# Weight sums on another engine, and a reordered entry of the down stage

### What does this kernel compute?

```python
xn = _layernorm(x)                                   # x: (4, 512, 1024) f32
qkv = einsum('bsc,cf->bsf', xn, Wqkv) + bqkv         # three parts of 256
attn = softmax(q @ k.T / sqrt(256))
attn_out = (attn @ v) @ Wo + bo
xf = xn / 128.0
gate, up = xf @ w_gate.T, xf @ w_up.T                # 2752 inner features, ternary weights
inter_q = trunc(clip(silu(gate) * up * 128, -128, 127))
down = inter_q @ w_down.T
ffn_out = trunc(clip(down * 128, -128, 127))
out = x + attn_out + ffn_out
```

### What was edited?

The four weight sums of a tile are made by VectorE instead of GpSimd, spread over its second half of the tile. The down weights get a buffer of their own (`down_in`), so that the load of the second down tile is issued early. Activations come back in another order, and the first down tile takes its products in three groups in that order. The errors and low parts of the first down tile are spread out on VectorE and ScalarE. Where TensorE branches on the flag for the half tile and the down tiles, the body without low products now stands first. A pool for DMA descriptors in SBUF is made smaller.

```diff
+        down_in = sb("down_in", [P, DN + DT * P], F32)
-        dn_in = sums0.bitcast(F32)[:, 0:DN]
-        wo_in = sums0.bitcast(F32)[:, DN:DN + DT * P]
+        dn_in = down_in[:, 0:DN]
+        wo_in = down_in[:, DN:DN + DT * P]
-        OTHER = 2 * DN + 2 * DT * P
+        OTHER = 0
...
+            load_down(1)
+
             sp.wait_ge(spilled[0], 16 * (SPILLED // 2))
             sp.wait_ge(spilled[1], 16 * (SPILLED - SPILLED // 2))
-            sp.wait_ge(lo_sum_ok, 2 * IT + 2)
-            bring_back(0, act_q[:, FREE_SLOT:HALF_SLOT, :], 1, 4)
-
             sp.wait_ge(up0_ready, UNITS - 1)
             bring_back(1, in_xn(0), 4, 8)
             bring_back(2, in_xn(1), 8, 12)
 
+            sp.wait_ge(lo_sum_ok, 2 * IT + 2)
+            bring_back(0, act_q[:, FREE_SLOT:HALF_SLOT, :], 1, 4)
+
+            sp.wait_ge(up0_ready, UNITS)
+            bring_back(3, in_xn(2), 12, 16)
+            bring_back(4, in_xn(3), 16, 20)
...
-            load_down(1)
-
-            sp.wait_ge(up0_ready, UNITS)
-            bring_back(3, in_xn(2), 12, 16)
-            bring_back(4, in_xn(3), 16, 20)
... (GpSimd)
-                if 1 <= n <= NI:
-                    weight_sums(n, n % 2)
... (TensorE)
-                with pe.If_ne(low_reg, 0):
+                with pe.If_eq(low_reg, 0):
+                    body(False)
+                with pe.Else():
                     body(True)
-                with pe.Else():
-                    body(False)
...
-            BEFORE = KEPT + list(range(4, 12))
-            AFTER = list(range(12, 20))
+            ORDERS = [[NI - 1, NI] + list(range(4, 12)), [1, 2, 3] + list(range(12, 16)), list(range(16, 20))]
+            ALL_TILES = ORDERS[0] + ORDERS[1] + ORDERS[2]
...
                     for c in range(B):
-                        whole_tiles(c, low, AFTER, False, True, 1 if c == B - 1 else None).then_inc(dn_ready, 1)
+                        whole_tiles(c, low, ORDERS[1], False, False)
+                    for c in range(B):
+                        whole_tiles(c, low, ORDERS[2], False, True, 1 if c == B - 1 else None).then_inc(dn_ready, 1)
... (VectorE)
+            def weight_sum(n, par, i):
...
+                if i == 0:
+                    dve.wait_ge(off_ok, 2 * n)
+                    nc.vector.tensor_tensor(made(0), w(1, 0), w(1, 1), ALU.add).then_inc(s_step, 1)
...
                 gate_1(n, 0, par)
                 if prepare:
                     off_grid(n + 1, 1 - par)
+                    weight_sum(n + 1, 1 - par, 0)
+                    weight_sum(n + 1, 1 - par, 2)
+                else:
+                    wo_error(0, 0, first_wo)
+                    dn_error(0, 0, 0, first_pieces)
                 gate_0(n, 1, par)
                 if prepare:
                     gu_error(n + 1, 1 - par, 0)
-                else:
-                    dn_errors(0, 0, first_pieces, first_wo)
+                    weight_sum(n + 1, 1 - par, 1)
                 up_1(n, 0, par)
                 inter_1(n, 0, par)
                 if prepare:
+                    weight_sum(n + 1, 1 - par, 3)
                     gu_error(n + 1, 1 - par, 1)
+                else:
+                    dn_error(0, 0, 1, first_pieces)
... (ScalarE)
-                else:
-                    dn_low(0, 0, [1], first_pieces)
...
             copy_part3(NI, 1, 1)
             silu_1(NI, 1, 1)
+            dn_low(0, 0, [1], first_pieces)
...
-    nc = bacc.Bacc("TRN2", target_bir_lowering=False, num_devices=1)
+    nc = bacc.Bacc("TRN2", target_bir_lowering=False, num_devices=1, dynamic_dma_scratch_size=2048)
```

More of the change, by code:

```diff
@@ L314, in spill_tile, with load_down @@
                              act_q[:, slot, :]).then_inc(spilled[slot], 16)
+            def load_down(h):
+                if not (isinstance(h, int) and h == 1):
+                    sp.wait_ge(lo_sum_ok, 2 * h + 2 * IT)
+                sp.dma_start(dn_in, w_down[bass.ds(h, 1)].rearrange("a p n -> p (a n)")).then_inc(dn_in_ok, 16)
+                sp.dma_start(wo_in, w_o[bass.ds(h, 1)].rearrange("a p d c -> p (a d c)")).then_inc(wo_in_ok, 16)
             def bring_back(i, dst, lo, hi):
@@ L449, in token_sums @@
                 pool.wait_ge(t_step, base + 16)
[L451 to L465, removed]
             pool.wait_ge(xhi_ok, 2 * TT)
@@ L883, in first_jobs @@
                         pe.wait_ge(q_ok, B * NI + (c + 2))
-                        whole_tiles(c, low, BEFORE, True, False)
+                        whole_tiles(c, low, ORDERS[0], True, False)
                         if low:
@@ L887, in first_jobs @@
                         half_tiles(c, dn_hi, not low, False)
-                        whole_tiles(c + 1, low, BEFORE, False, False)
+                        whole_tiles(c + 1, low, ORDERS[0], False, False)
                         if c == 0:
@@ L897, in jobs @@
                         bank_free(c)
-                        whole_tiles(c, low, BEFORE + AFTER, True, False)
+                        whole_tiles(c, low, ALL_TILES, True, False)
                         bank_free(c + 1)
@@ L903, in jobs @@
                         project(c, par).then_inc(dn_ready, 1)
-                        whole_tiles(c + 1, low, BEFORE + AFTER, False, True)
+                        whole_tiles(c + 1, low, ALL_TILES, False, True)
                         project(c + 1, par, h + 1 if c + 1 == B - 1 and not last else None).then_inc(dn_ready, 1)
@@ L1000, in off_grid, with w, made @@
                                             ALU.subtract).then_inc(off_ok, 1)
+            def weight_sum(n, par, i):
+                def w(g, half):
+                    return gu_hi[:, par, g, half * HK:(half + 1) * HK, :].rearrange("p k c -> p (k c)")
+                def made(i):
+                    return gu_s[:, par, i, :, :].rearrange("p k c -> p (k c)")
+                if i == 0:
+                    dve.wait_ge(off_ok, 2 * n)
+                    nc.vector.tensor_tensor(made(0), w(1, 0), w(1, 1), ALU.add).then_inc(s_step, 1)
+                elif i == 2:
+                    dve.wait_ge(off_ok, 2 * n)
+                    nc.vector.tensor_tensor(made(2), w(1, 0), w(0, 0), ALU.subtract).then_inc(s_step, 1)
+                elif i == 1:
+                    dve.wait_ge(s_step, 4 * n - 3)
+                    nc.vector.tensor_tensor(made(1), made(0), w(0, 0), ALU.subtract).then_inc(s_step, 1)
+                else:
+                    dve.wait_ge(s_step, 4 * n - 1)
+                    nc.vector.tensor_tensor(made(3), w(0, 1), made(1), ALU.subtract).then_inc(s_step, 1)
             def gu_error(n, par, g):
@@ L1175, in _ @@
             off_grid(1, 1)
+            for i in (0, 2, 1, 3):
+                weight_sum(1, 1, i)
             for g in range(2):
@@ L1317, in dn_scales, with wo_error, dn_error @@
                 block_scales(h + (QKV + IT), 1 - par, par, False, DN_VALUE, 1.0 / W_UNIT, value_unit[:, 2:3])
-            def dn_errors(h, par, places=pieces, wo=wo_in):
+            def wo_error(h, par, wo=wo_in):
                 part_error(3 * h + (2 * (QKV + IT) + 1), wo_parts[par][:, 0, :], unit[:, par, 1:2], wo)
-                for g, (w, lo, hi) in enumerate(places):
-                    part_error(3 * h + (2 * (QKV + IT) + g + 2), dn_hi[par][:, lo:hi, :].rearrange("p i c -> p (i c)"),
-                               unit[:, par, 0:1], w)
+            def dn_error(h, par, g, places=pieces):
+                w, lo, hi = places[g]
+                part_error(3 * h + (2 * (QKV + IT) + g + 2), dn_hi[par][:, lo:hi, :].rearrange("p i c -> p (i c)"),
+                           unit[:, par, 0:1], w)
             tile_b(1, 1, first=True)
@@ L1367, in tile_c @@
                 if last < 2:
-                    dn_errors(h + 1, 1 - par)
+                    wo_error(h + 1, 1 - par)
+                    for g in range(2):
+                        dn_error(h + 1, 1 - par, g)
                 dve.wait_ge(xf_in_ok[par], loads)
```

### What does the profiler show before the change?

The page is one execution under the profiler, slowest core; times in us unless marked ns, Lnnn a source line. Parts: engine busy times, 40 slices in busy tenths (PEclk is TensorE's granted clock), DMA queues, the critical chain, the costliest instruction groups (busy, mean ns, idle before and its releaser), DMA issues.

```text
span 1036.2 us, 14072 instructions
## 1 busy us (share of the span) xinstructions
PE 970.9 (94%) x4696; PEld 463.2 (45%) x4696; DVE 782.6 (76%) x1361; ACT 581.5 (56%) x852; POOL 223.8 (22%) x216
## 2 busy tenths in 40 slices
PE   7999999998999999999999999999999689999997
PEld 5557475643444444444443444444444233444443
DVE  7877864676778777777877777787877559888875
ACT  4543527565666555656655666666556455555551
POOL 0059930202222222211222222222220000000000
PEclk8999999999999999999999999999999889999999
DMA  7020201111111111111111111011130594444421
GB/s 264 28 82 2 81 0 61 42 42 42 61 35 48 61 61 61 61 61 61 49 52 61 61 61 61 36 45 61 61 116 6 230 368 153 144 152 142 142 92 41
DMA packets 18311, 85.15 MB, mean 82 GB/s; under 512 B 2272, under 2 KB 3552, under 8 KB 12512
## 3 DMA queue, kind: packets, MB, share of 16 engines
q1 hardware_dynamic: 18272, 84.62, 22.5%
HBM read 65.21 MB, written 18.35 MB: 81 GB/s over the span
## 4 chain that ended last, share of the span: by engine, by line
PE 53%; DVE 15%; issue 14%; ACT 13%; DMA 2%; POOL 1%; ACTq 0%; SPq 0%; DVEq 0%; POOLq 0%
PE ps L695 19%; PE ps L868 12%; DVE gu_in L1004 7%; ACT gu_w L1488 4%; PE ps L843 4%; PE ps L526 2%; PE ps L574 2%; PE ps L528 2%; PE ps L530 2%; DMA tx<-w_down 2%; PE ps L553 2%; DVE work L1225 1%; ACT work L1566 1%; PE ps L539 1%; PE ps L543 1%
## 5 line engine op out<-in xcount | busy, mean ns | idle before, releaser
L695 PE MATMUL ps<-xn,gu_w 128*128 128x512 f16 x1680 | 388.6, 383 | 38.3 <-POOL has_lo L403 18.8
L695 PEld LDWEIGHTS ps<-xn,gu_w 128*128 128x128 f16 x1680 | 164.5, 98 | 247.6 <-POOL has_lo L403 28.6
L1566 ACT ACTIVATE work<-work 128x512 f32<-128x512 f32 (+1 forms) x88 | 55.1, 627 | 140.0 <-DVE work L1225 100.7
L1004 DVE SCALAR_TENSOR_TENSOR gu_in<-gu_w,unit,gu_in 128x1024 f32<-128x1024 f16 x42 | 89.3, 2128 | 0.0
L1195 DVE SCALAR_TENSOR_TENSOR work<-work 128x512 f16<-128x512 f32 (+1 forms) x120 | 83.1, 692 | 4.2
L399 POOL PARTITION_ALL_REDUCE gmax<-wmax x33 | 13.7, 415 | 335.7 <-DVE wmax L932 235.8
L695 PE MATMUL ps<-xn,gu_s 128*128 128x512 f16 x336 | 79.4, 379 | 0.0
L695 PE MATMUL ps<-tx,gu_s 128*128 128x512 f16 x336 | 76.1, 379 | 0.4 <-DVE work L1202 0.4
L1188 DVE TENSOR_SCALAR work<-work 128x512 f32<-128x512 f32 (+1 forms) x120 | 51.6, 430 | 31.1 <-ACT work L1566 29.8
L1493 ACT ACTIVATE gu_w<-gu_in,to_unit_n 128x1024 f16<-128x1024 f32 x42 | 48.2, 1148 | 44.4 <-DVE gu_in L1004 44.4
L1202 DVE TENSOR_TENSOR work<-ps,work 128x512 f32<-128x512 f32 x42 | 29.1, 692 | 48.0 <-ACT work L1605 47.9
(11 more groups left out here) (185 smaller groups left out, 1774.7 us busy)
## 6 DMA issues: line engine op xcount, KB each, us to landing
gu_in<-w_gu SPq DMA_DIRECT2D x21, 1024.0 KB, 4.8
tx<-w_down SPq DMA_DIRECT2D x7, 1408.0 KB, 7.1
spill<-act_q SPq DMA_DIRECT2D x19, 512.0 KB, 2.6
xn<-spill SPq DMA_DIRECT2D x4, 2048.0 KB, 15.2
tx<-x_feat SPq DMA_DIRECT2D x8, 1024.0 KB, 5.8
gu_in<-x_tok SPq DMA_DIRECT2D x8, 512.0 KB, 3.9
gu_w<-x_tok SPq DMA_DIRECT2D x8, 512.0 KB, 6.5
out<-tx SPq DMA_DIRECT2D x16, 256.0 KB, 2.7
```

What stands on the lines that cost most here:

```text
L695: mm = nc.tensor.matmul(ps[:, bank, :], w[k], x[k][part], start=(start and k == 0 and part == 0), stop=(k == HK - 1 and part == 1), skip_g ...
L1004: nc.vector.scalar_tensor_tensor(gu_in[:, g, :], flat_hi(par, g), unit[:, par, g:g + 1], gu_in[:, g, :], ALU.mult, ALU.subtract).then_inc( ...
L1566: nc.scalar.activation(mag[r, buf, :], src, ACT.Abs, scale=scale).then_inc(mag_ok, 1)
```

### How long did it take before?

| what | before |
|---|---|
| time, median of 3 runs | 1036.79 us (1036.33 to 1038.95) |
| the profiled execution's own time | 1038.08 us |
| its span | 1036.2 us |
| TensorE matmul busy | 970.9 us (94%) |
| VectorE busy | 782.6 us (76%) |
| ScalarE busy | 581.5 us (56%) |
| GpSimd busy | 223.8 us (22%) |
| mean granted clock of TensorE | 0.984 |

### Faster or slower?

New time over old: 0.949, so faster.

The changed kernel takes 985.12 us (median of four runs, 984.3 to 985.41), against 1037.41 us for the kernel before on the same chips: a ratio of 0.949, 95% interval 0.948 to 0.951, 52 us less. The profiled execution took 985.41 us, its span is 983.6 us.

A forecast was written before the change was run, and what follows sets the result against it. TensorE was taken as the limit in the gate and up stage. Of at most 33 us idle there, less 4 for VectorE, 29 were counted, plus 7 at the down entry: 1036.8 - 29 - 7 = 1001 us, range 992 to 1014.

The forecast's parts named there:

- The late flag: Gate and up stage: TensorE waits for has_lo 20 times, 18.8 us in all; sums on VectorE bring it some 3 us early.
- the 0.7 us gap behind it: TensorE's idling at register loads and branch behind the flag wait, 14.2 us in all, expected to vanish too.
- that is at most 33 us: Gate and up stage: ceiling of the gain, TensorE's idle time from the flag waits and the gaps behind them.
- The 4 us taken off for VectorE: Gate and up stage: VectorE's four added operations per tile precede sums TensorE soon needs, cutting the gain to 29 us.
- The way to the other side: Additions at 0.7 us delay VectorE 2.8 us per tile, error operation stays long: 1041 us; slower given 0.03.
- 7 us predicted: Down stage entry: 7 of 9 us waited are saved, from 5.3 us for gate sum and 3.7 us for activations.
- the prediction said 7: Down stage entry: loads start about 7 us earlier, since they no longer wait for the flag sum.
- The zero term for the branch order: TensorE's branch: the jump over the low-part body costs the same at either end, so nothing is counted.

### Why was the prediction wrong: the waits were right, their price was not?

The changed kernel takes 985 us where 1001 us and a range of 992 to 1014 were predicted: 52 us less instead of 36. The gain comes in the main from moving the four weight sums from GpSimd to VectorE. It brings the flag in time and, at once, shortens the row of VectorE's work that TensorE waits for next. The prediction counted the first and took the second for a small cost, and it priced the waits too low.

**The late flag held, as a cause with a second one right behind it.** The prediction said that GpSimd's flag came late for no reason of data, because the engine had just made the weight sums, and that moving them to VectorE would remove TensorE's wait and the 0.7 us gap behind it. With only the sums moved the kernel took 996.5 us instead of 1037.2, 41 of the 52 us; with only the sums moved back it took 1022.7. In the trace before, the reduction started some 5.9 us behind the last weight sum in tile after tile and 3.5 us behind the ScalarE sum that it reduces; after, it starts 0.1 us behind that sum. With a single addition of one column put ahead of the reduction, the 6 us were there again and the kernel took 1076.5 us. So it is GpSimd's change from an addition to the reduction that makes the flag late, whatever the size. The Trainium skill, GPSIMD Engine Reference, section 2.1, says that the first call of a freshly loaded kernel on GpSimd pays a load of about 6 us (5.95 us measured there) that shows as no instruction. The trace agrees in size, with 5.7 to 6.4 us put down to "issue" in the loop; here it is paid in every one of the tiles, with MODIFY_POOL_CONFIG instructions at each change, and not only once.

The second cause is VectorE's gate sum, an addition that TensorE needs for the third product after the flag. In a tile of the kernel before (start us, us, engine, line):

```profile
693.51 4.91 PE L695 MATMUL ps<-xn,gu_w 128*128 128x512 f16 x22
...
699.21 0.39 PE L695 MATMUL ps<-xn,gu_w 128*128 128x512 f16 x1 [0.78 <-POOL has_lo L403]
699.33 0.69 DVE L1207 TENSOR_TENSOR work<-ps,work 128x512 f32<-128x512 f32 x1 [0.21 <-ACT work L1609]
...
700.34 2.12 PE L695 MATMUL ps<-xn,gu_w 128*128 128x512 f16 x9 [0.75 <-issue]
```

The 25th product of this row needs the gate sum. Without a pause it would start at 693.51 + 24 x 0.216 = 698.69 us; it starts at 700.56, 1.9 us late. The gate sum ends at 700.02, so it alone would have held TensorE until about 700.08. With the flag in time and the gate sum where it was, the tile would have gained about 0.5 of the 1.9 us (an estimate; over the 20 tiles, some 10 of the 41 us). The rest of the gain is VectorE's: from the operation that TensorE's products release to the end of the gate sum its row takes 18.4 us before (681.63 to 700.02) and 17.2 us after (649.31 to 666.55). No run brought the flag in time and left VectorE's row as it was, so this split stays an estimate. But neither half is enough: with the flag in time and every sum made twice on VectorE the kernel took 1023.1 us, as much as with the sums on GpSimd and all else changed (1022.7).

**The step that failed: "that is at most 33 us".** I took the idle time in the list of waits as the ceiling of the gate and up stage. The stage gave 40.9 us. Two things are not in that list.
- Ends of products are modelled, at 0.38 us, while products start 0.216 us apart. Each gap therefore hides 0.16 us. With two gaps in each of 20 tiles that is 6.6 us: the pauses were 39.6 us and not 33.
- Behind the longest waits the clock fell. The granted clock over the 12 us behind the wait of 3.5 us and over the 12 us around one of 1.2 us, in the kernel before, as busy times of engines, clock, DMA share and GB/s:

```profile
252.00:264.00 12.00, 11.29 (x45) 4.80 (x45) 6.46 (x9) 2.95 (x5) 0.45 (x1) 0.86 0.15 63
552.00:564.00 12.00, 10.07 (x39) 3.94 (x38) 6.93 (x13) 7.18 (x11) 0.37 (x1) 0.86 0.24 87
```

0.86 of full speed over 12 us costs 1.7 us each, 3.4 us in all; in the kernel after, the whole stage is at 1.00. The first of them, cut into 4 us pieces, shows 0.61 right behind the wait. From the 43.0 us go 2.1 us of short pauses for the gate sum that the changed kernel has, and 40.9 are left.

**The 4 us taken off for VectorE: right in sign, 2.1 us in size.** The sums took 0.42 us each, 1.7 us in a tile. The two error operations fell from 2.17 to 1.28 us, 1.8 us in a tile. The one paid for the other. That the whole row still became 1.2 us shorter is also a matter of place. Two of the sums stand where VectorE had waited for ScalarE before:

```profile
687.51 0.69 DVE L1202 TENSOR_TENSOR work<-ps,work 128x512 f32<-128x512 f32 x1 [0.67 <-ACT work L1605]
```

What a longer row costs was shown by making every sum twice: 1.7 us more on VectorE in a tile cost 38 us in all, TensorE waiting 1.7 us in each tile for the gate sum. The way to the other side that the prediction named, sums at 0.7 us and error operations as long as before, was thus a real one; at that price half of it would have cost about 19 us (an estimate). The error operations were slow because of GpSimd's additions beside them. With the additions gone all 42 took 1.28 us, with the sums alone moved as well; and in the kernel before, the first of these two started ahead of the additions, the second ran beside them:

```profile
238.04 1.27 DVE L1004 SCALAR_TENSOR_TENSOR gu_in<-gu_w,unit,gu_in 128x1024 f32<-128x1024 f16 x1
...
239.26 1.14 POOL L460 TENSOR_TENSOR gu_s<-gu_w 128x512 f16<-128x512 f16 x1 [6.97 <-issue]
...
240.88 2.17 DVE L1004 SCALAR_TENSOR_TENSOR gu_in<-gu_w,unit,gu_in 128x1024 f32<-128x1024 f16 x1
```

The Trainium skill, SBUF — State Buffer, section "Who interferes with whom", says that a VectorE instruction with two inputs in SBUF contends with a GpSimd instruction that reads SBUF; the trace agrees, with 2.17 us beside the sums and 1.28 us without.

**The entry of the down stage: right waits, 7 us predicted, 13 in the two stretches, 15 alone.** The prediction counted 7 of the 9 us that TensorE waited, 5.3 for the gate sum and 3.7 for activations. The order of the first down tile's error operations and low parts on VectorE and ScalarE is worth 8 us, shown by putting it back alone (993.2 us). The wait of 3.7 us for activations from DRAM went with the earlier loads: they were issued 28.2 us behind the last tile's first weight-sum product before (813.87 against 785.7) and 19.3 us after (765.46 against 746.2), 9 us earlier where the prediction said 7. Before and after (start us, us, queue, line):

```profile
813.87 0.90 SPq L317 DMA_DIRECT2D xn<-spill  x2
```

```profile
765.46 0.80 SPq L326 DMA_DIRECT2D xn<-spill  x2
```

The wait stays away with the errors put back, and is there (3.4 us) with the sums alone moved. Which of the own buffer, the order of loads and products and the smaller descriptor pool does it was not run. The mis-sized term is again what follows a wait. The two stretches of the entry, before and then after (same columns as above):

```profile
785.70:824.80 39.10, 32.52 (x139) 13.96 (x138) 24.31 (x43) 19.95 (x29) 0.81 (x2) 0.91 0.27 108
824.80:857.00 32.20, 23.52 (x96) 9.28 (x95) 19.26 (x35) 15.46 (x20) 0.72 (x2) 0.89 0.88 360
```

```profile
746.20:777.70 31.50, 29.95 (x139) 13.44 (x138) 24.27 (x44) 19.91 (x29) 0.82 (x2) 1.00 0.45 182
777.70:804.40 26.70, 20.47 (x95) 8.69 (x93) 18.82 (x34) 15.57 (x20) 0.72 (x2) 0.94 0.90 361
```

TensorE idled 15.3 us there before and 7.8 us after, 7.5 us less. So the 7 us counted were the idle time alone, and right for it. The rest of the 13.0 us, 5.5 us, for which the prediction had no term, fits its clock: 0.91 and 0.89 before, 1.00 and 0.94 after. The Trainium skill, TensorE: Matmul & The Clock Gate, Part 1, says that the clock is a gate with two levels, 1.2 and 2.4 GHz, and that idleness lowers it; the rows agree: with the old order of the errors put back, eight products take 3.59 us behind a wait of 5.3 us, the lower level, and in the changed kernel 1.90 us behind one of 1.6 us, the higher.

**The zero term for the branch order held.** The prediction took the order of the two bodies at TensorE's branch as worth nothing. With the old order put back alone the kernel took 984.6 us, no difference within the spread. Short gaps of 0.9 and 0.5 us do come back in its trace, but another of 1.5 us goes. The gap of 5.0 us ahead of the second down tile is still there in the changed kernel, at 6.2 us. The profile puts it down to "issue" in some of the kernels and to ScalarE's work in others (5.2 us with the sums alone moved, 5.5 us with the old branch order); what it is, no run here settles.

**Not counted:** the first weight-sum product of tile 1 comes 1.4 us later in the changed kernel, where the four sums of tile 1 stand on VectorE in front of attention's last steps. That they are the reason is not shown: with the old branch order and the same sums it comes at 226.1 us, earlier than in the kernel before (227.4).

### What carries over to other kernels?

Look at where an engine's operation starts against the data it needs, not only at how long it takes: GpSimd here cost 6 us at each change from an addition to the reduction, so give it one kind of operation where its result is waited for. Price a removed wait by the period of the loop and the granted clock behind it, not by the idle column alone, and look for what would hold the engine next: here the gate sum would have held TensorE almost as long as the flag did. And when work is moved to an engine that seems to have a quarter of its time free, find the one result of it that is waited for: here an average of 76% busy hid a row of work without any slack.

### What did the runs show of the hardware that was not expected?

- GpSimd: an addition of 128x1 ahead of a PARTITION_ALL_REDUCE delays it by some 6 us, as much as four sums of 128x512. Reduction behind reduction costs nothing of the kind (0.1 us behind its data).
- TensorE's register loads and branch cost 0.7 us of idle time when the wait before them blocked, and nothing when it did not: 24 products in 5.34 us across them, 0.216 us from start to start.
- TensorE's granted clock fell behind pauses that look small: behind 1.2 and 0.7 us with one product between them (0.86 over the 12 us around them), and, in the kernel with the addition of one column, behind 2.2 and 0.7 us in 19 of 20 tiles (0.95 over the stage).
- VectorE: f16 additions of 128x512 took 0.42 us each, GpSimd's 1.15 to 2.1 us; an operation with two inputs in SBUF took 1.27 us alone and 2.17 us beside them.
